# Queries of the last cross attention: the norm as a factor per score row, from f32 squares summed in four quarters of a bank

## The chip, the cores and the metric

The kernel runs on one core of one Trainium2 chip. The metric is the device time of one execution in microseconds. Engines: TensorE (PE; its weight loads PEld), VectorE (DVE), ScalarE (ACT), GpSimd (POOL), and SyncE (SP), whose queue issues most transfers.

## The reference, cut to what matters

Two layers work on x (16 sequences of 32 tokens, 512 wide): a quantised cross attention, a self attention and a feed-forward in the first, and in the second a cross attention, a self attention and a gated feed-forward. The change lies in the second layer's cross attention, with 32 query heads of 128, 8 key heads, and a context of 512 tokens for each of the 16 sequences:

```python
q = (hidden_states @ Wq.T).reshape(bsz, q_len, H, HD).transpose(0, 2, 1, 3)
k = (cross_attention_states @ Wk.T)...   # 8 heads, each repeated for 4 query heads
q = _rmsnorm(q, q_norm_w)                # q * rsqrt(mean(q*q over 128) + 1e-5) * w
k = _rmsnorm(k, k_norm_w)
scores = jnp.einsum('bhqd,bhkd->bhqk', q, k) / np.sqrt(HD) + attention_mask
probs = softmax(scores); out = probs @ v; return out @ Wo.T
```

## The kernel before

The program is written by hand for each engine: each has its own list of instructions, and semaphores (`wait_ge`, `then_inc`) are all that orders them against each other. f32 values are kept as pairs of f16 (a high part and the rest, the low part), and a product of two such values is three f16 products (`split3`, L584 to L586): high by high, high by low, low by high.

**The query stage.** x transposed (512 rows, all 512 tokens as columns) lies as xTh, xTl. For each of the 32 heads SyncE loads 256 KB of Wq (L414); it issues a head's load when VectorE has split the weights that lay in the same slot four heads before (`q_low`). ScalarE makes the high part (L1770), VectorE the low part (L1324), TensorE makes 12 products of 128x128 weights by 512 columns into bank n % 4 (semaphore `q_unit`). The result has the head's 128 dimensions in the rows and the 512 tokens in the columns. Then the norm: ScalarE squares the bank (L1775) and makes the square's high part (L1779), GpSimd its low part (L2052); two products with a matrix of 1/128 (L776, L777) put each token's mean square into every row; ScalarE takes logarithm and exponential of it (L1785, L1787), VectorE multiplies the bank by it and by the factor of its row (`wqk`, L1330), and writes the high part of the result to Qh (L1332), GpSimd the low part to Ql (L2055). TensorE's order is written out: the products of head n, then the norm products of head n - 1. A head's bank may be written again when L1330 of the head four before is done (`q_full`). For heads 4 to 7 ScalarE also makes a piece of the first context's high part (L1803), GpSimd its low part four heads later (L2066). TensorE starts the batches when L1330 of the last head is done:

```python
            qstep(NH, 0, False, True)
            pe.wait_ge(s["q_full"], NH)
```

**The batches.** For each of the 16 sequences there are two periods (`hh`), 32 in all (`e`). A period has eight units of 12 products, four for keys and four for values, each into one of the banks 0, 1, 5, 6 in turn; ScalarE reads each bank out as high part, VectorE as low part (L1369 keys, L1372 values; `u_low`). Behind unit 5 TensorE sums the squares of four key heads (L815) in four quarters of one bank: each product has 32 columns of weights and writes 32 rows; behind units 5 and 7 it makes the scores in the same quarter form (L830), 32 query tokens of four key heads in one bank, and behind units 6 and 7 the product of the previous period's probabilities with the values. VectorE multiplies each bank of scores by the key norm R and by 1/QS (`scaled`, L1384), adds the mask and takes the maximum (L1387); ScalarE takes the exponential. Two banks serve the scores in turn, and the second pair of a period waits for `scaled` of the first.

After the batches come the output projection, the last self attention and the gated feed-forward, which the change does not touch.

Of the kernel before, what the change touches and what calls it, by code (L numbers as in the profile page):

```python
# [38 lines left out]
QS = 64.0  # L39
# [8 lines left out]
CONSTS = 5  # L48
# [12 lines left out]
def build(nc, A, out):  # L61
    ctx = ExitStack()
    with ctx:
# [30 lines left out]
        ones16 = sb("ones16", [P, P], F16)  # L94
        ones32 = sb("ones32", [P, S])
        cosT = sb("cosT", [P, S])
        sinT = sb("sinT", [P, S])
# [79 lines left out]
        taken[0] = 7168  # L177
# [73 lines left out]
        NQ = 4  # L251
        wqr = [view(KC * HD).rearrange("p (c n) -> p c n", c=KC) for _ in range(NQ)]
        wqh = [view(KC * HD, F16).rearrange("p (c n) -> p c n", c=KC) for _ in range(NQ)]
        wql = [view(KC * HD, F16).rearrange("p (c n) -> p c n", c=KC) for _ in range(NQ)]
        kvs = [wqr[2].rearrange("p c n -> p (c n)"), wqr[3].rearrange("p c n -> p (c n)")]
        sqf = [view(N) for _ in range(2)]
        sqh = [view(N, F16) for _ in range(2)]
        sql = [view(N, F16) for _ in range(2)]
        Rq = [view(N) for _ in range(2)]
        qf = [view(N) for _ in range(2)]  # L260
        assert taken[0] < 10240
# [83 lines left out]
        def _(sp):  # L345
# [65 lines left out]
            def load_wq(r, h, wait):  # L411
                if wait is not None:
                    sp.wait_ge(s["q_low"], wait)
                sp.dma_start(wqr[r].rearrange("p c n -> p (c n)").rearrange("p (o n) -> p o n", o=1), A["Wq"][:, bass.ds(h, 1), :]).then_inc(wq_loaded[r], 16)  # L414
# [174 lines left out]
        def _(pe):  # L589
# [45 lines left out]
            def scores(g):  # L635
                pe.wait_ge(s["rope_done"], (g + 1) * (G + 1))
                if after(g, 1):
                    pe.wait_ge(s["t_low"], g)
                else:
                    pe.wait_ge(s["const_loaded"], 64)  # L640
# [121 lines left out]
            def qstep(n, r, unit, norm):  # L762

                if unit:
                    pe.wait_ge(s["q_low"], n + 1)
                    if not isinstance(n, int) or n >= NQ:
                        pe.wait_ge(s["q_full"], n - NQ + 1)
                    for c in range(KC):
                        mm = split3(bank[r][:], wqh[r][:, c, :], wql[r][:, c, :], xTh[:, c, :], xTl[:, c, :], c == 0, c == KC - 1)
                    mm.then_inc(s["q_unit"], 1)  # L770
                if norm:
                    m, rp = n - 1, (r - 1) % 2
                    pe.wait_ge(s["q_sql"], m + 1)
                    if not isinstance(m, int) or m >= 2:
                        pe.wait_ge(s["q_ln"], m - 1)
# [3 lines left out]
            for n in range(NQ):  # L779
                qstep(n, n, True, n > 0)  # L780
            for hq in range(1, NH // NQ):
                for r in range(NQ):
                    qstep(hq * NQ + r, r, True, True)
            qstep(NH, 0, False, True)
            pe.wait_ge(s["q_full"], NH)


            def unit_bank(b, hh, u):
                n = b * 2 * UB + hh * UB + u
                if not isinstance(b, int) or n >= 4:  # L790
                    pe.wait_ge(s["u_low"], n - 3)
                return bank[U_B[u % 4]]
# [18 lines left out]
            def sum_squares(e):  # L811
                pe.wait_ge(s["q_sql"], NH + G * (e + 1))
# [270 lines left out]
        def _(ve):  # L1083
            ve.memset(neghalf[:], -0.5).then_inc(s["const_ready"], 1)
            ve.memset(ones16[:], 1.0).then_inc(s["const_ready"], 1)
            ve.memset(ones32[:], 1.0 / HD).then_inc(s["const_ready"], 1)
# [56 lines left out]
            ve.wait_ge(s["const_loaded"], 64)  # L1143
# [96 lines left out]
            def kv_low(a, lo, hi, n, ho):  # L1240
# [3 lines left out]
                ve.scalar_tensor_tensor(out=lo[:, :, blk], in0=wqr[2 + a], scalar=WS, in1=hi[:, :, blk], op0=ALU.mult, op1=ALU.subtract).then_inc(s["kv_low"], 1)  # L1244
# [73 lines left out]
            ve.wait_ge(s["wqk_step"], 2)  # L1318

            def qstep(n, r, weight, full):  # L1320
                if weight:
                    r2 = (r + 2) % NQ
                    ve.wait_ge(s["q_high"], n + 3)
                    ve.scalar_tensor_tensor(out=wql[r2], in0=wqr[r2], scalar=WS, in1=wqh[r2], op0=ALU.mult, op1=ALU.subtract).then_inc(s["q_low"], 1)  # L1324
                if full:
                    rp = (r - 1) % NQ
                    ve.wait_ge(s["q_root"], n)
                    if not isinstance(n, int) or n - 1 >= 2:
                        ve.wait_ge(s["ql_done"], n - 2)
                    ve.scalar_tensor_tensor(out=qf[rp % 2], in0=bank[rp][:], scalar=wqk[:, 0:1], in1=Rq[rp % 2], op0=ALU.mult, op1=ALU.mult).then_inc(s["q_full"], 1)  # L1330
                    ve.wait_ge(s["q_full"], n)
                    ve.tensor_copy(Qh[:, bass.ds(n - 1, 1)].rearrange("p o b s -> p (o b s)"), qf[rp % 2]).then_inc(s["qh_done"], 1)  # L1332

            qstep(-2, 2, True, False)
            qstep(-1, 3, True, False)
            for n in range(NQ):
                qstep(n, n, True, n > 0)
            for hq in range(1, NH // NQ - 1):
                if hq == 3:
                    ve.wait_ge(s["f_loaded"], 240 + 64)  # L1340
                    ve.tensor_tensor(gzx[0:NG].rearrange("p (m j) -> p m j", j=8), gzp[0:NG].rearrange("p (m o) -> p m o", o=1).to_broadcast([NG, 64, 8]), sh8[0:NG].rearrange("p (o j) -> p o j", o=1).to_broadcast([NG, 64, 8]), ALU.logical_shift_right).then_inc(s["g_znib"], 1)
                if hq == 4:
                    ve.wait_ge(s["g_znib"], 1)
                    ve.tensor_scalar(gzx[0:NG], gzx[0:NG], 15, None, ALU.bitwise_and).then_inc(s["g_znib"], 1)
                if hq == 5:
                    ve.wait_ge(s["g_znib"], 2)
                    ve.tensor_scalar(gzc[0:NG], gzx[0:NG], 1.0, WS, ALU.add, ALU.mult).then_inc(s["g_zc"], 1)
                for r in range(NQ):
                    qstep(hq * NQ + r, r, True, True)
            for n in range(NH - NQ, NH + 1):  # L1350
                qstep(n, n % NQ, n + 2 < NH, True)
# [27 lines left out]
            def soft(e, i):  # L1379
                g0, g1 = 2 * i, 2 * i + 1  # L1380
                m = e * G + g0

                def scaled(g):
                    ve.scalar_tensor_tensor(out=tmp[:, g, :], in0=bank[3 + g % 2][:], scalar=1.0 / QS, in1=R, op0=ALU.mult, op1=ALU.mult).then_inc(s["sc_mul"], 1)  # L1384

# [37 lines left out]
            def batch(b, before, two):  # L1423
                for hh in range(2):
                    e = 2 * b + hh
                    for u in range(UB):
# [10 lines left out]
                        if u == 0 and before and (two or hh == 1):  # L1437
                            out_low4(e - 2, b - 1, hh)
                        if hh == 0 and u == 4:
# [178 lines left out]
        def _(act):  # L1618
# [6 lines left out]
            act.dma_start(ccaus, A["a_caus"]).then_inc(s["const_loaded"], 16)  # L1625

# [102 lines left out]
            def kv_split(a, ho, hi, b0):  # L1729
                act.wait_ge(kv_loaded[a], ho * 16 + 16 + KV_BASE)  # L1730
                nc.scalar.activation(hi[:, :, bass.ds((ho * 2 + a - b0) * HD, HD)], wqr[2 + a], ACT.Copy, scale=WS).then_inc(s["kv_high"], 1)
# [31 lines left out]
            def qstep(n, r, weight, unit, norm):  # L1763
                if weight:
                    r2 = (r + 2) % NQ

                    act.wait_ge(wq_loaded[r2], 16 * ((n + 2) // NQ) + 16 if isinstance(n, int) else (n + (2 - r2)) * (16 // NQ) + 16)
                    if not isinstance(n, int) or n + 2 >= NQ:
                        act.wait_ge(s["q_unit"], n + 2 - NQ + 1)
# [459 lines left out]
```

## Time and profile before

| | |
|---|---|
| median of 3 runs | 1634.9 us (1630.37 to 1635.28) |
| the profiled execution: its time | 1629.91 us |
| its span, first to last instruction | 1628.1 us |
| mean granted clock of TensorE | 0.966 |
| TensorE busy | 1517.6 us, 93% |
| VectorE, ScalarE, GpSimd busy | 1074.9, 927.7, 516.7 us |
| query stage | 383.05 to 492.42 us |
| batches | from 492.42 us, last key squares at 1340.1 us |

A matmul's record is longer than the distance to the next one, since products overlap in the engine; the distance of two starts is what one costs in a stream. An f32 product stands in the records as two.

### The profile page before, as it was taken

To read this page: it belongs to the slowest core of one execution; us is meant where nothing else is said; L and a number is where in the kernel's file an instruction comes from. 1 tells how busy PE (TensorE), PEld (TensorE's weight loads), DVE (VectorE), ACT (ScalarE), POOL (GpSimd) and SP (SyncE) were. 2 spreads that over 40 slices of the span, in tenths; PEclk is the share of its full clock that TensorE was granted. 3 is DMA by queue.
4 is the path that set the end of the run, shared out by engine and by line. 5 is a ranking of instruction groups with operands and counts; after the bars stand their busy time and mean duration, and the time that the engine had idled before them with its cause. 6 is when DMAs were issued, how large, how long until landed. Compare 5 with 4: busy or idle time off the path is not lost.

```text
span 1628.1 us, 28519 instructions
## 1 busy us (share of the span) xinstructions
PE 1517.6 (93%) x11312; PEld 762.8 (47%) x11312; DVE 1074.9 (66%) x1961; ACT 927.7 (57%) x1676; POOL 516.7 (32%) x392
## 2 busy tenths in 40 slices
PE   3599998988999999999999999999999999888699
PEld 1256664443343444444545454545454544455344
DVE  6688986676875766766767676766766675545423
ACT  5567763335895665756575657575757565423311
POOL 1198880003884322322232223222323221101000
PEclk9899998978999999999999999999999999989799
DMA  9645534822232423433343334333433246201032
GB/s 340 217 137 149 156 118 159 287 82 85 74 96 65 98 72 91 102 87 80 84 110 84 81 86 109 87 77 89 100 92 72 72 92 185 97 2 40 14 103 85
DMA packets 210509, 173.21 MB, mean 106 GB/s; under 512 B 145399, under 2 KB 154008, under 8 KB 208200
## 3 DMA queue, kind: packets, MB, share of 16 engines
q1 hardware_dynamic: 209224, 171.32, 37.9%
q8 instruction: 89, 1.46, 0.4%
q14 instruction: 44, 0.36, 0.1%
q10 hardware_dynamic: 1152, 0.08, 0.0%
HBM read 128.06 MB, written 9.73 MB: 85 GB/s over the span
## 4 chain that ended last, share of the span: by engine, by line
PE 78%; DVE 8%; POOL 4%; DMA 4%; issue 3%; ACT 3%; SPq 0%; POOLq 0%; ACTq 0%; DVEq 0%
PE bank L584 23%; PE bank L585 22%; PE bank L586 22%; PE bank L830 5%; DMA area<-in_ctx 3%; PE bank L644 1%; PE bank L815 1%; POOL area L2032 1%; POOL area L2015 1%; DVE area L1118 1%; DVE Ql L1190 1%; POOL area L2052 1%; DVE area L1155 1%; DVE area L1158 1%; ACT area L1646 1%
## 5 line engine op out<-in xcount | busy, mean ns | idle before, releaser
L584 PE MATMUL bank<-area 128*128 128x512 f16 (+2 forms) x1664 | 481.6, 318 | 3.7 <-DVE area L1330 2.2
L585 PE MATMUL bank<-area 128*128 128x512 f16 (+2 forms) x1664 | 483.9, 318 | 0.0
L586 PE MATMUL bank<-area 128*128 128x512 f16 (+2 forms) x1664 | 482.1, 317 | 0.0
L2081 POOL TENSOR_TENSOR area<-area 128x512 f16<-128x512 f32 x128 | 148.6, 1161 | 299.1 <-ACT area L1823 299.1
L584 PEld LDWEIGHTS bank<-area 128*128 128x128 f16 (+1 forms) x1664 | 154.3, 97 | 148.7 <-issue 15.7
L586 PEld LDWEIGHTS bank<-area 128*128 128x128 f16 (+1 forms) x1664 | 154.5, 98 | 121.2 <-issue 0.8
L585 PEld LDWEIGHTS bank<-area 128*128 128x128 f16 (+1 forms) x1664 | 154.5, 98 | 113.8 <-issue 0.6
L1828 ACT ACTIVATE area<-bank 128x512 f16<-128x512 f32 x128 | 76.6, 598 | 220.1 <-PE bank L586 217.7
L1369 DVE SCALAR_TENSOR_TENSOR area<-bank,area 128x512 f16<-128x512 f32 x128 | 88.4, 691 | 164.1 <-ACT area L1824 164.0
L1372 DVE SCALAR_TENSOR_TENSOR area<-bank,area 128x512 f16<-128x512 f32 x128 | 88.1, 688 | 92.5 <-ACT area L1828 92.5
L1822 ACT ACTIVATE area<-bank 128x512 f16<-128x512 f32 x128 | 79.8, 624 | 96.1 <-PE bank L586 96.1
L2085 POOL TENSOR_TENSOR area<-area 128x512 f16<-128x512 f32 x33 | 38.5, 1167 | 282.4 <-ACT area L1861 282.4
L584 PE MATMUL bank<-xTh,area 128*128 128x512 f16 x288 | 112.2, 390 | 5.8 <-DVE area L1324 2.5
L585 PE MATMUL bank<-xTl,area 128*128 128x512 f16 x288 | 111.8, 388 | 0.0
L586 PE MATMUL bank<-xTh,area 128*128 128x512 f16 x288 | 111.7, 388 | 0.0
L2002 POOL TENSOR_TENSOR rstd<-vare,neghalf 128x1 f32<-128x1 f32 x24 | 19.1, 797 | 280.5 <-DVE vare L1056 280.5
L584 PE MATMUL bank<-area,Qh 128*128 128x512 f16 x256 | 100.2, 392 | 4.8 <-DVE Ql L1190 3.3
L585 PE MATMUL bank<-area,Qh 128*128 128x512 f16 x256 | 100.0, 391 | 0.0
L586 PE MATMUL bank<-area,Ql 128*128 128x512 f16 x256 | 99.6, 389 | 0.0
L830 PE MATMUL bank<-area 128*32 128x512 f16 x1536 | 94.5, 380 | 2.1 <-DVE area L1384 1.6
L1846 ACT ACTIVATE area<-area 128x512 f32<-128x512 f32 x128 | 91.5, 725 | 5.5 <-DVE area L1390 5.5
L1384 DVE SCALAR_TENSOR_TENSOR area<-bank,area 128x512 f32<-128x512 f32 x128 | 87.9, 687 | 7.0 <-DVE area L1384 0.5
(229 smaller groups left out, 2883.6 us busy)
## 6 DMA issues: line engine op xcount, KB each, us to landing
area<-in_ctx SPq DMA_DIRECT2D x16, 1024.0 KB, 11.8
xn<-in_ctxT SPq DMA_DIRECT2D x16, 1024.0 KB, 4.9
area<-in_g_q SPq DMA_DIRECT2D x33, 256.0 KB, 2.9
g_pairs<-area SPq DMA_DIRECT2D x33, 256.0 KB, 2.1
Qh<-g_pairs SPq DMA_DIRECT2D x33, 256.0 KB, 2.7
area<-in_qw_q SPq DMA_DIRECT2D x32, 256.0 KB, 2.9
area<-in_scales_q SPq DMA_DIRECT2D x32, 256.0 KB, 4.0
area<-in_qw_o SPq DMA_DIRECT2D x32, 256.0 KB, 3.5
```

The costliest lines, as they stand in the source:

```text
L584: nc.tensor.matmul(ps, lh, rh, start=first, stop=False)
L585: nc.tensor.matmul(ps, lh, rl, start=False, stop=False)
L586: return nc.tensor.matmul(ps, ll, rh, start=False, stop=last)
L830: mm = nc.tensor.matmul(o[j * S:(j + 1) * S, :], lo[:, h, :], ro[:, hh, j, :], start=(p3 == 0), stop=(p3 == 2))
L1369: ve.scalar_tensor_tensor(out=Kl[:, hh, u, :], in0=ps[:], scalar=1.0 / WS, in1=Kh[:, hh, u, :], op0=ALU.mult, op1=ALU.subtract).then_inc(s ...
L1372: ve.scalar_tensor_tensor(out=Vl[:, u - G, o], in0=ps[:], scalar=1.0 / WS, in1=Vh[:, u - G, o], op0=ALU.mult, op1=ALU.subtract).then_inc(s ...
L1384: ve.scalar_tensor_tensor(out=tmp[:, g, :], in0=bank[3 + g % 2][:], scalar=1.0 / QS, in1=R, op0=ALU.mult, op1=ALU.mult).then_inc(s["sc_mul ...
L1822: nc.scalar.activation(ksqh[:, u, :], ps[:], ACT.Square, scale=1.0 / WS).then_inc(s["q_sqh"], 1)
L1828: nc.scalar.activation(Vh[:, u - G, hh * 512:hh * 512 + 512], ps[:], ACT.Copy, scale=1.0 / WS).then_inc(s["u_high"], 1)
L1846: nc.scalar.activation(tmp[:, g, :], tmp[:, g, :], ACT.Exp, bias=nmaxx[:, g:g + 1], accum_out=sumx[:, g:g + 1]).then_inc(s["sc_exp"], 1)
L2081: pool.tensor_tensor(ksql[:, j, :], ksq[j % 2], ksqh[:, j, :], ALU.subtract).then_inc(s["q_sql"], 1)
L2085: pool.tensor_tensor(gl16, gf, gh16, ALU.subtract).then_inc(s["w_low"], 1)
```

## The change

The queries are no longer multiplied by their norm. ScalarE reads a head's bank twice: the square, kept as f32 (`sqf`, eight slots), and the high part of the product with `wqk` (Qh); VectorE reads it once for the low part (Ql, `query_low`). After every fourth head TensorE sums the squares of four heads (`query_squares`): four f32 products with 32 columns of 1/128 (`qones`), each into its quarter of bank 4 or 7, so that row 32 j + s of the bank holds, in each column, the mean square of head j for that column's token. VectorE multiplies by a table that keeps column s in row s (`q_diag`, a new constant input) and sums over it (`query_norm`): 16 numbers per row, one for each sequence. The eight groups fill `rqs`, 128 by 128. In the first batch ScalarE takes logarithm and exponential of all of `rqs` at once, VectorE scales it by 1/QS, and `scaled` then reads its column as the factor per score row in place of the constant. The heads are computed in another order (`qhead`), so that four in a row are those of four key heads that share a bank of scores. The groups for heads 0 to 27 stand behind heads 5, 9, ..., 29, the last one behind the second unit of the first batch. GpSimd has none of the queries' work any more. TensorE's wait for the last head (`q_full`) is gone; the first two units of the batches wait until heads 28 and 29 are read (`ql_done`), and ScalarE's first unit for all 32.

The weights' slots move to 6144 and up in the shared area, `fbias` to 2048; `ones32` goes, `ones16`, `cosT` and `sinT` now lie in `rqs`; ScalarE's queue issues one constant more at the start, and the first layer's scores wait for five constants instead of four.

```diff
-QS = 64.0
+QS = 16.0
@@ queries' buffers @@
+        sqf = [view(N) for _ in range(2 * G)]
+        qones = view(S)
+        qd = view(N).rearrange("p (b s) -> p b s", b=B)
+        SS_B = [4, 7]
+        def qhead(n):
+            return n // 16 * 16 + n % 4 * 4 + n // 4 % 4
@@ TensorE @@
-                if norm:
-                    m, rp = n - 1, (r - 1) % 2
-                    pe.wait_ge(s["q_sql"], m + 1)
-                    nc.tensor.matmul(bank[4 + rp][:], onesm[:], sqh[rp], start=True, stop=False)
-                    nc.tensor.matmul(bank[4 + rp][:], onesm[:], sql[rp], start=False, stop=True).then_inc(s["q_ss"], 1)
-            pe.wait_ge(s["q_full"], NH)
+            def qstep(n):
+                r = n % NQ
+                pe.wait_ge(s["q_low"], n + 1)
+                if n >= NQ:
+                    pe.wait_ge(s["ql_done"], n - NQ + 1)
+                for c in range(KC):
+                    mm = split3(bank[r][:], wqh[r][:, c, :], wql[r][:, c, :], xTh[:, c, :], xTl[:, c, :], c == 0, c == KC - 1)
+                mm.then_inc(s["q_unit"], 1)
+            def query_squares(k):
+                pe.wait_ge(s["q_sq"], G * k + G)
+                pe.wait_ge(s["wqk_step"], 3)
+                if k >= 2:
+                    pe.wait_ge(s["q_full"], k - 1)
+                for j in range(G):
+                    mm = nc.tensor.matmul(bank[SS_B[k % 2]][j * S:(j + 1) * S, :], qones, sqf[k % 2 * G + j], start=True, stop=True)
+                mm.then_inc(s["q_ss"], 1)
+            for n in range(NH):
+                qstep(n)
+                if n % G == 1 and n >= G:
+                    query_squares(n // G - 1)
@@ TensorE, first batch @@
+                elif n < 2:
+                    pe.wait_ge(s["ql_done"], NH - NQ + n + 1)
+                        if e == 0 and u == 1:
+                            query_squares(NH // G - 1)
@@ VectorE @@
-                    ve.scalar_tensor_tensor(out=qf[rp % 2], in0=bank[rp][:], scalar=wqk[:, 0:1], in1=Rq[rp % 2], op0=ALU.mult, op1=ALU.mult).then_inc(s["q_full"], 1)
-                    ve.tensor_copy(Qh[:, bass.ds(n - 1, 1)].rearrange("p o b s -> p (o b s)"), qf[rp % 2]).then_inc(s["qh_done"], 1)
+            ve.memset(qones, 1.0 / HD).then_inc(s["wqk_step"], 1)
+            def query_low(n):
+                h = qhead(n)
+                ve.wait_ge(s["qh_done"], n + 1)
+                ve.scalar_tensor_tensor(out=Ql[:, h].rearrange("p b s -> p (b s)"), in0=bank[n % NQ][:], scalar=wqk[:, 0:1], in1=Qh[:, h].rearrange("p b s -> p (b s)"), op0=ALU.mult, op1=ALU.subtract).then_inc(s["ql_done"], 1)
+            def query_norm(k):
+                ve.wait_ge(s["q_ss"], k + 1)
+                ve.tensor_tensor(qd, bview(SS_B[k % 2], B, S), qdiag[:].rearrange("p (o s) -> p o s", o=1).to_broadcast([P, B, S]), ALU.mult).then_inc(s["q_full"], 1)
+                ve.tensor_reduce(rqs[:, k * B:(k + 1) * B], qd, AX_X, ALU.add).then_inc(s["q_ln"], 1)
@@ VectorE, batches @@
-                    ve.scalar_tensor_tensor(out=tmp[:, g, :], in0=bank[3 + g % 2][:], scalar=1.0 / QS, in1=R, op0=ALU.mult, op1=ALU.mult)
+                    ve.scalar_tensor_tensor(out=tmp[:, g, :], in0=bank[3 + g % 2][:], scalar=rqs[:, col(g)], in1=R, op0=ALU.mult, op1=ALU.mult)
+                        if e == 0 and u == 1:
+                            query_norm(NH // G - 1)
+                        if e == 0 and u == 4:
+                            ve.wait_ge(s["q_root"], 2)
+                            ve.tensor_scalar(rqs[:], rqs[:], 1.0 / QS, 0.0, ALU.mult, ALU.add).then_inc(s["q_root"], 1)
@@ ScalarE @@
+            def query_weight(n):
+                nc.scalar.activation(wqh[n % NQ], wqr[n % NQ], ACT.Copy, scale=WS).then_inc(s["q_high"], 1)
+            def query_high(n):
+                k, slot = n // G, n // G % 2 * G + n % G
+                act.wait_ge(s["q_unit"], n + 1)
+                if k >= 2:
+                    act.wait_ge(s["q_ss"], k - 1)
+                nc.scalar.activation(sqf[slot], bank[n % NQ][:], ACT.Square, scale=1.0 / WS).then_inc(s["q_sq"], 1)
+                nc.scalar.activation(Qh[:, qhead(n)].rearrange("p b s -> p (b s)"), bank[n % NQ][:], ACT.Copy, scale=wqk[:, 0:1]).then_inc(s["qh_done"], 1)
@@ ScalarE, first batch, behind unit 2 @@
+                            act.wait_ge(s["q_ln"], NH // G)
+                            nc.scalar.activation(rqs[:], rqs[:], ACT.Ln, bias=epst[:, 0:1]).then_inc(s["q_root"], 1)
+                            nc.scalar.activation(rqs[:], rqs[:], ACT.Exp, scale=-0.5).then_inc(s["q_root"], 1)
@@ GpSimd @@
-                    pool.tensor_tensor(sql[r % 2], sqf[r % 2], sqh[r % 2], ALU.subtract).then_inc(s["q_sql"], 1)
-                    pool.tensor_tensor(Ql[:, bass.ds(n - 2, 1)].rearrange("p o b s -> p (o b s)"), qf[r % 2], Qh[:, bass.ds(n - 2, 1)].rearrange("p o b s -> p (o b s)"), ALU.subtract).then_inc(s["ql_done"], 1)
```

## Rows read from the trace of the kernel before

**Rows 1.** The page's part 1: engine, busy us (share of the span), instructions.
```profile
PE 1517.6 (93%) x11312; PEld 762.8 (47%) x11312; DVE 1074.9 (66%) x1961; ACT 927.7 (57%) x1676; POOL 516.7 (32%) x392
```

**Rows 2.** Busy time by stretch: each engine, then granted clock, DMA share, GB/s.
```profile
383.05:492.42 109.37, 100.77 (x448) 42.87 (x449) 74.89 (x98) 94.86 (x161) 83.88 (x67) 0.98 0.30 89
492.42:495.80 3.38, 3.38 (x9) 1.20 (x10) 0.41 (x1) 0.00 (x0) 1.15 (x1) 0.51 0.00 0
```

**Rows 3.** Groups of instructions, 383.05 to 492.42: busy us, mean ns, then idle before.
```profile
L585 PE MATMUL bank<-xTl,area 128*128 128x512 f16 x128 | 49.3, 385 | 0.0
...
L2052 POOL TENSOR_TENSOR area<-area 128x512 f16<-128x512 f32 x32 | 42.1, 1315 | 29.2 <-ACT area L1779 29.2
L2055 POOL TENSOR_TENSOR Ql<-area,Qh 128x512 f16<-128x512 f32 x31 | 37.2, 1200 | 0.4 <-DVE Qh L1332 0.4
L1324 DVE SCALAR_TENSOR_TENSOR area<-area 128x512 f16<-128x512 f32 x31 | 27.3, 883 | 5.2 <-ACT area L1770 5.2
...
L1330 DVE SCALAR_TENSOR_TENSOR area<-bank,wqk,area 128x512 f32<-128x512 f32 x32 | 24.0, 750 | 28.1 <-ACT area L1787 28.1
L1785 ACT ACTIVATE area<-bank,epst 128x512 f32<-128x512 f32 x32 | 21.5, 672 | 1.2 <-PE bank L777 0.7
L1779 ACT ACTIVATE area<-area 128x512 f16<-128x512 f32 x32 | 20.2, 630 | 1.0
...
L1775 ACT ACTIVATE area<-bank 128x512 f32<-128x512 f32 x32 | 19.0, 593 | 10.8 <-PE bank L586 10.7
L1770 ACT ACTIVATE area<-area 128x512 f16<-128x512 f32 x29 | 17.8, 613 | 0.0
...
L776 PE MATMUL bank<-area,onesm 128*128 128x512 f16 x32 | 12.3, 383 | 6.4 <-POOL area L2052 6.2
```

**Rows 4.** Timeline of TensorE in one steady head: start us, us.
```profile
459.65 0.38 PE L776 MATMUL bank<-area,onesm 128*128 128x512 f16 x1
...
462.67 0.38 PE L776 MATMUL bank<-area,onesm 128*128 128x512 f16 x1
```

**Rows 5.** Timeline of TensorE, first products and end of the query stage.
```profile
383.05 0.58 PE L584 MATMUL bank<-xTh,area 128*128 128x512 f16 x1 [2.48 <-DVE area L1324]
...
387.34 0.38 PE L584 MATMUL bank<-xTh,area 128*128 128x512 f16 x1
...
487.06 0.38 PE L777 MATMUL bank<-area,onesm 128*128 128x512 f16 x1
...
492.42 0.61 PE L584 MATMUL bank<-area 128*128 128x512 f16 x1 [2.23 <-DVE area L1330]
```

**Rows 6.** f32 products by line (ns min/median/max), and one timeline row of transposes.
```profile
L644 PE MATMUL bank<-area x256: 192/276/402, 101.9 to 250.7; 128*128 128x32 f32 x128
...
L650 PE MATMUL bank<-ident,area x32: 272/273/273, 113.1 to 258.9; 128*128 128x128 f32 x32
...
258.57 0.60 PE L650 MATMUL bank<-ident,area 128*128 128x128 f32 x4
```

**Rows 7.** Timeline of TensorE where it switches to quarters and back.
```profile
509.39 0.38 PE L586 MATMUL bank<-area 128*128 128x512 f16 x1
509.70 0.61 PE L815 MATMUL bank<-area,onesm 128*32 128x512 f16 x8
510.14 1.47 PE L830 MATMUL bank<-area 128*32 128x512 f16 x24
511.54 0.39 PE L584 MATMUL bank<-area 128*128 128x512 f16 x1
```

**Rows 8.** L1384 by line, then timeline around it in a middle period.
```profile
L1384 DVE SCALAR_TENSOR_TENSOR area<-bank,area x128: 678/688/693, 515.6 to 1355.8; 128x512 f32<-128x512 f32 x128
...
755.35 1.48 DVE L1384 SCALAR_TENSOR_TENSOR area<-bank,area 128x512 f32<-128x512 f32 x2
...
757.33 1.48 PE L830 MATMUL bank<-area 128*32 128x512 f16 x24
```

**Rows 9.** DMA of L414 (Wq), by line.
```profile
DMA to landing us min/median/max: 2.6/2.7/5.2
```

More of the change, by code:

```diff
@@ L47 @@
 FILLS = 7
-CONSTS = 5
+CONSTS = 4
 POOL_SIN = (1, 3)
@@ L254, in build @@
         wql = [view(KC * HD, F16).rearrange("p (c n) -> p c n", c=KC) for _ in range(NQ)]
[L255 to L261, printed above, removed]
+        SS_B = [4, 7]
+        def qhead(n):
+            return n // 16 * 16 + n % 4 * 4 + n // 4 % 4
+        assert taken[0] <= 10240
         C_AT, W_AT, SQ_AT, PACK_AT, KV_AT = 10240, WO_AT, SQ_START, PACKED_AT, AREA - 8192
@@ L1334, in _ @@
[L1334 to L1339, printed above, removed]
+            ve.memset(qones, 1.0 / HD).then_inc(s["wqk_step"], 1)
+            def query_weight(n):
+                ve.wait_ge(s["q_high"], n + 1)
+                ve.scalar_tensor_tensor(out=wql[n % NQ], in0=wqr[n % NQ], scalar=WS, in1=wqh[n % NQ], op0=ALU.mult, op1=ALU.subtract).then_inc(s["q_low"], 1)
@@ L1340, in _ @@
+            query_weight(0)
+            query_weight(1)
+            for n in range(NH):
+                if n == 12:
                     ve.wait_ge(s["f_loaded"], 240 + 64)
                     ve.tensor_tensor(gzx[0:NG].rearrange("p (m j) -> p m j", j=8), gzp[0:NG].rearrange("p (m o) -> p m o", o=1).to_broadcast([NG, 64, 8]), sh8[0:NG].rearrange("p (o j) -> p o j", o=1).to_broadcast([NG, 64, 8]), ALU.logical_shift_right).then_inc(s["g_znib"], 1)
-                if hq == 4:
+                if n == 16:
@@ L1343, in _ @@
                     ve.wait_ge(s["g_znib"], 1)
                     ve.tensor_scalar(gzx[0:NG], gzx[0:NG], 15, None, ALU.bitwise_and).then_inc(s["g_znib"], 1)
-                if hq == 5:
+                if n == 20:
                     ve.wait_ge(s["g_znib"], 2)
                     ve.tensor_scalar(gzc[0:NG], gzx[0:NG], 1.0, WS, ALU.add, ALU.mult).then_inc(s["g_zc"], 1)
[L1348 to L1351, printed above, removed]
+                if n + 2 < NH:
+                    query_weight(n + 2)
@@ L1353, in packed_step @@
+                if n % G == 2 and n > G:
+                    query_norm(n // G - 1)
+                query_low(n)
             def packed_step(m, k):
@@ L1803, in _ @@
                 nc.scalar.activation(ch[0][:, c, :], ctxf[:, c, :], ACT.Copy).then_inc(s["c_first"], 1)
-                qstep(NQ + c, c, True, True, True)
-            for hq in range(2, NH // NQ - 1):
-                for r in range(NQ):
-                    qstep(hq * NQ + r, r, True, True, True)
+                query_weight(NQ + c + 2)
+                query_high(NQ + c)
+            for n in range(2 * NQ, NH):
+                if n + 2 < NH:
+                    query_weight(n + 2)
+                query_high(n)
             def unit_high(b, hh, u):
@@ L1825, in unit_high @@
                 else:
-                    if u == G and (not isinstance(b, int) or e >= 2):
+                    if n == G:
+                        act.wait_ge(s["q_ss"], NH // G)
+                    if u == G and e >= 2:
                         act.wait_ge(s["ox_done"], e - 1)
@@ L1888, in batch @@
                             wo_high(EARLY_AT.index((b, hh, u)))
-            for n in range(NH - NQ, NH + 1):
-                qstep(n, n % NQ, n + 2 < NH, n < NH, True)
             batch(0, 0, False, False, True)
@@ L2059, in ctx_low @@
                 pool.tensor_tensor(cl[par], ctxf[:], ch[par], ALU.subtract).then_inc(s["c_low"], 1)
-            for n in range(NQ):
-                qstep(n, n, True, n >= 2)
-            for c in range(KC):
-                qstep(NQ + c, c, True, True)
             for c in range(KC):
```

120 lines of the change are left out of this document (39 added, 81 removed).

## The prediction

> **What bounds the kernel now.** I read the page first: TensorE is busy 93% of the span [rows 1], so a change counts where it lets TensorE's products start earlier. The stage that the change rewrites, the queries of the last cross attention, runs from its first product at 383.05 us to the first key product of the batches at 492.42 us: 109.4 us [rows 2, 5]. The view of busy time by stretch shows TensorE at 100.8 of these, but the duration of a product in the records (about 380 ns) is longer than the distance between two starts. The timeline of a steady head gives that distance: from one norm product (L776) to the next 14 products pass in 462.67 - 459.65 = 3.02 us, 0.2157 us each [rows 4]. The stage holds 3 x 128 projection products and 2 x 32 norm products [rows 3], 448 x 0.2157 = 96.6 us, so 12.8 us of the stage are no product work. The reader should see three pieces in the rows. The first head takes 4.29 us instead of 2.59 [rows 5], at the half clock. The last product of the stage (the L777 that belongs to head 30) starts at 487.06, and from there the stage waits for the last head's square, split, norm, logarithm, exponential and scaling, until 492.42 [rows 5]: 5.36 us for 0.65 us of products. The rest, 12.8 - 1.7 - 4.7 = 6.4 us, is waits inside the heads; the idle time before L776 (6.4 us in all, part of it in the tail), released by GpSimd's L2052, is where the rows show most of it [rows 3].
>
> No engine is far from the pace. Per head ScalarE has five instructions of 613, 593, 630, 672 and 630 ns (the last, L1787, is like L1779), 3.14 us [rows 3]; GpSimd two of 1315 and 1200 ns, plus four pieces of context; TensorE 3.02 us. That is why taking work from one alone would not do much, and why this change has to be followed on all of them.
>
> After the stage TensorE runs the batches. Their first products come after the long wait and at a granted clock of 0.51: nine starts in 3.38 us [rows 2], so eight distances that at 0.2157 would be 1.73 us; 1.65 us are lost.
>
> **What the change takes away.** Per head: both norm products (L776, L777), ScalarE's split of the square (L1779), logarithm and exponential (L1785, L1787), GpSimd's two subtractions (L2052, L2055) and VectorE's 750 ns product and the cast behind it. What stays or comes per head: ScalarE 613 (weight) + 593 (square) + one copy from the bank with the factor, priced like the square at 593: 1.80 us. VectorE: weight split, mean 883 ns with its long cases, and one product from the bank into Ql, priced by L1330 at 750: 1.63 us; every fourth head two more of one 128x512 pass each, by the same row 1.5 us, 0.4 per head. GpSimd: only the four context pieces. All are under TensorE's 12 x 0.2157 = 2.59 us, with 0.5 us or more to spare; heads 4 to 7 add a 613 ns context piece on ScalarE, 2.41 us, still under. So TensorE sets the pace everywhere.
>
> Is anything behind TensorE late? Head n+4 reuses a bank: it needs the square and the copy on ScalarE (1.2 us after the product's end) and the product on VectorE (0.75), some 2 us, while three heads (7.8 us) pass. The weights of head n+3 are split after head n's copy: 1.2 + 0.6 + 0.75 + 0.9 = 3.5 us against 5.2. A Wq load of 256 KB lands 2.7 us after its issue, 5.2 at most [rows 9]; it is issued when the split four heads before is done, several heads ahead. None of these waits binds, so I cost them at nothing; the cover is gone if a head's chain on ScalarE and VectorE grows by 1.7 us. The order of the heads only changes which rows of Wq a load of the same size reads. The extra constant load on ScalarE's queue, the one memset fewer and the wait for five constants instead of four are at the program's start, in front of nothing that this stage waits for: nothing. The new memset of qones stands ahead of the first weight split, on the path: below nothing it can't be, above it is under the 750 ns of a whole 512-wide product for 32 columns; I take 0.1.
>
> The time of TensorE without the squares: 4.29 + 31 x 2.59 = 84.5 us instead of 109.4, 24.9 less. The batches then start without a wait (units 0 and 1 need heads 28 and 29 read out, units 2 and 3 use other banks), so the 1.65 us of the half clock go too. The last head's tail moves beside the first units: its copy and its product on VectorE take 2 us, the first unit 2.6, so ScalarE's wait for all 32 costs nothing. Together 24.9 + 1.65 - 0.1 = **26.4 us** gained before the new squares are paid.
>
> **What the new squares cost.** Eight groups of four f32 products, 128x32 weights by 128x512, each into a quarter of the bank's rows. Seven lie between the heads, the eighth behind the second unit of the first batch; all on TensorE's path. The trace has no f32 product of this width; three things bound it.
>
> How long one streams: f32 products stand in the records twice (L644: 256 records [rows 6]; the code has 16 for each of 8 groups, 128). So one is two passes. f32 transposes of 128 columns follow each other in (0.60 - 0.273) / 3 = 0.109 us [rows 6], so 512 columns take at most 0.436 us per pass; f16 ones take 0.2157, the lower bound. I take 0.436, since it is the f32 row. The Trainium skill (FP8 and Floating Point Precision, TensorE Precision Notes) says that true fp32 is four passes through the array: an estimate of 4 x 0.2157 = 0.863 us for a product where the rows give at most 0.872; the sum by it would be -7.6 instead of -7.4.
>
> How they overlap: the f16 squares of the keys (L815) are eight products in quarters, ordered by half and then by quarter, and take 510.14 - 509.70 = 0.44 us, two distances instead of eight: the four quarters run together, and the second of a quarter waits for the first [rows 7]. In the new group the two passes of one quarter stand one behind the other, before the next quarter's. If products start in order, the second pass of quarter 0 starts at 0.436, quarter 1 with it, its second pass at 0.872, and so on: five steps instead of two, 2.18 us.
>
> The switch between whole width and quarters: 509.70 - 509.39 - 0.216 = 0.09 into it, and 511.54 - 510.14 - 6 x 0.2157 = 0.11 out of it [rows 7]; 0.2 a group.
>
> A group is 2.38 us, eight are 19.0. **Sum: 19.0 - 26.4 = -7.4 us.** The bounds of a group: two passes of 0.2157 and the switch, 0.63, up to eight of 0.436 and the switch, 3.69.
>
> **In the batches.** VectorE's `scaled` (128 of them) reads its factor per row instead of a constant. L1384 takes 688 ns; L1330, the same shape with a factor per row, 750 [rows 3, 8]. That is 0.06 us each. In a period the two end at 755.35 + 1.48 = 756.83, the products that wait for them start at 757.33 [rows 8]: 0.5 us of cover against 0.12. Nothing; without cover four in each of 32 periods are 8 us. Logarithm and exponential of 128 columns, once, and a small scaling in the first batch are under one 672 ns pass each and four units ahead of their use.
>
> **The rivals.**
> (a) The quarters overlap fully, passes and all: 2 x 0.436 + 0.2 = 1.07 us a group, 8.6 in all, -17.8 us, 1617.1. For it: f16 quarters do [rows 7]. Against it: in those rows the same quarter's second product waited, and here it stands in front of the next quarter. The staircase at the shorter pass (5 x 0.2157 + 0.2 = 1.28, -16.2) ends beside it. The Trainium skill (TensorEngine Tiling (Array Packing), Key Properties) has different tiles run their weight loads and products in parallel; by that rule it is this case.
> (b) f32 products don't overlap at all: 3.69 us a group, 29.5 in all, +3.1 us, 1638.0, slower. For it: no row shows two f32 products side by side. Against it: the quarters are the same ones that overlap in f16. It decides from 26.4 / 8 = 3.3 us a group.
> (c) The factor per row lands on the path of each period: -7.4 + 8.1 = +0.7, 1635.6. Against it: the 0.5 us of cover.
> (d) The staircase, -7.4.
>
> **How the numbers follow.** The profiled execution took 1629.9 us, 1.8 more than its span; against it the sum gives 1622.5. It lies 5.0 under the median of the three runs, 1634.9, of which the fastest is 1630.4; carried to the median the forecast is 1627.5. Chances: (d) 0.58, its own range 1623 to 1631; (a) with the short pass 0.20; (b) 0.12; (c) 0.07; something unseen that costs more 0.03. The range goes from under (a) to close under (b): 1615 to 1636. A change of 0.3%, 4.9 us, is about what these runs can tell from none. Faster by more: (a) and nine tenths of (d), 0.73. Within: most of (b) and (c) and the weak end of (d), 0.20. Slower by more: 0.07.
>
> **What the changed profile would show.** The stage from its first product to the first key product is near 101 us [(a) 92, (b) 110]; heads follow each other in 2.59 us without idle but for the groups, one distance of about 2.4 + 0.2 us in four heads; ScalarE idles some 0.7 us a head, GpSimd nearly all the stage; there is no half clock at the first batch. The prediction is wrong if the f32 records of a group start otherwise than as five steps, if one pass is not 0.43 us, if TensorE waits for ScalarE or VectorE inside a head, or if the periods of the batches lengthen.

## The result, and the profile after

The changed kernel takes 1613.7 us (median of 4 runs, 1611.7 to 1615.1), the kernel before 1633.7 beside it (4 runs): a ratio of 0.988, 95% interval 0.986 to 0.990. The forecast was 1627.5 with a range from 1615 to 1636: the right sign, but 1.3 us below the range, and the 7.4 us of gain that it named are less than half of the 20.0 measured. Timed again (4 more runs) the ratio was 0.989, 0.987 to 0.991.

The page of the changed kernel, its span, busy times and the chain that ended last:

```profile
span 1613.3 us, 28269 instructions
...
PE 1512.1 (94%) x11312; PEld 759.1 (47%) x11312; DVE 1064.6 (66%) x1946; ACT 888.4 (55%) x1614; POOL 436.9 (27%) x328
...
PE 79%; DVE 8%; DMA 4%; issue 3%; ACT 3%; POOL 2%; SPq 0%; POOLq 0%; ACTq 0%; DVEq 0%
```

Its profiled execution took 1615.1 us. The stretches of the query stage and of the first products of the batches, as in [rows 2]:

```profile
383.20:475.34 92.14, 92.14 (x441) 38.42 (x441) 54.46 (x79) 53.50 (x95) 4.62 (x4) 0.98 0.35 105
475.34:480.00 4.66, 4.66 (x23) 2.16 (x22) 1.01 (x2) 2.75 (x5) 0.71 (x1) 1.00 0.00 0
```

The stage takes 92.1 us instead of 109.4, and the first batch starts at the full clock (1.00 where it was 0.51). TensorE's first and last products of the stage, as in [rows 5]:

```profile
383.20 0.58 PE L590 MATMUL bank<-xTh,area 128*128 128x512 f16 x1 [2.49 <-DVE area L1330]
...
387.33 0.38 PE L590 MATMUL bank<-xTh,area 128*128 128x512 f16 x1
...
475.12 0.38 PE L592 MATMUL bank<-xTh,area 128*128 128x512 f16 x1
475.34 0.38 PE L590 MATMUL bank<-area 128*128 128x512 f16 x1
```

The last product of head 31 starts at 475.12 and the first key product 0.22 us behind it, the distance inside a stream; before, the first key product started 5.36 us behind the last product that had no tail to wait for. The first head still takes 4.13 us (4.29 before), since its first products start 0.38 to 0.43 us apart, at the half clock, and only the last four follow in 0.22. The groups of instructions of the stage, as in [rows 3]:

```profile
L590 PE MATMUL bank<-xTh,area 128*128 128x512 f16 x128 | 49.3, 385 | 2.5 <-DVE area L1330 2.5
...
L1335 DVE SCALAR_TENSOR_TENSOR Ql<-bank,wqk,Qh 128x512 f16<-128x512 f32 x31 | 23.3, 751 | 35.9 <-ACT Qh L1796 35.8
L1330 DVE SCALAR_TENSOR_TENSOR area<-area 128x512 f16<-128x512 f32 x31 | 23.2, 752 | 1.1 <-ACT area L1788 1.1
L1796 ACT ACTIVATE Qh<-bank,wqk 128x512 f16<-128x512 f32 x31 | 21.1, 681 | 0.0
L1795 ACT ACTIVATE area<-bank 128x512 f32<-128x512 f32 x31 | 18.5, 597 | 37.6 <-PE bank L592 37.6
L1788 ACT ACTIVATE area<-area 128x512 f16<-128x512 f32 x29 | 18.3, 630 | 0.0
...
L783 PE MATMUL bank<-area 128*32 128x512 f32 x56 | 7.5, 605 | 0.0
L1343 DVE TENSOR_REDUCE rqs<-area 128x16 f32<-128x512 f32 x7 | 4.8, 687 | 0.2
L1341 DVE TENSOR_TENSOR area<-bank,qdiag 128x512 f32<-128x512 f32 x7 | 4.8, 683 | 0.0
L2072 POOL TENSOR_TENSOR area<-xn,area 128x512 f16<-128x512 f32 x4 | 4.6, 1155 | 23.6 <-ACT area L1814 23.6
```

ScalarE now has 597 + 681 + 630 ns a head, VectorE 751 + 752, GpSimd only the four context pieces, and ScalarE's idle time is ended by TensorE (37.6 us before L1795). TensorE is held up nowhere inside the stage: its first line has 2.5 us of idle in all, at the start, and the groups of squares follow each other in 11.46 us (400.38, 411.84, ...), which is four heads of 2.59 and one group. The new squares, a group of four f32 products; the first three rows are the timeline across the group, the last is the timeline of 400.37 to 400.40 alone:

```profile
400.07 0.38 PE L592 MATMUL bank<-xTh,area 128*128 128x512 f16 x1
400.38 1.06 PE L783 MATMUL bank<-area 128*32 128x512 f32 x8
401.38 0.39 PE L590 MATMUL bank<-xTh,area 128*128 128x512 f16 x1
...
400.38 0.64 PE L783 MATMUL bank<-area 128*32 128x512 f32 x4
```

From the last whole-width product to the next one 1.31 us pass, so a group costs 1.31 - 0.22 = **1.09 us** and not the 2.38 forecast. There are eight records, two for each product; four of them start at once. The line of `scaled` in all periods, as in [rows 8]:

```profile
L1398 DVE SCALAR_TENSOR_TENSOR area<-bank,rqs,area x128: 741/748/753, 498.0 to 1338.1; 128x512 f32<-128x512 f32 x128
```

The mean of one is 748 ns instead of 688, as costed.

### The profile page after: what moved, and what is told of

Same layout as the page of the kernel before. It is cut to its first block, busy times and chain, and to the rows that moved or that the text cites. A ratio compares the mean times of both kernels' runs of the same rounds, so it can differ in the third digit from the quotient of the medians.

```text
span 1613.3 us, 28269 instructions
## 1 busy us (share of the span) xinstructions
PE 1512.1 (94%) x11312; PEld 759.1 (47%) x11312; DVE 1064.6 (66%) x1946; ACT 888.4 (55%) x1614; POOL 436.9 (27%) x328
## 4 chain that ended last, share of the span: by engine, by line
PE 79%; DVE 8%; DMA 4%; issue 3%; ACT 3%; POOL 2%; SPq 0%; POOLq 0%; ACTq 0%; DVEq 0%
PE bank L590 24%; PE bank L592 23%; PE bank L591 23%; PE bank L836 5%; DMA area<-in_ctx 3%; PE bank L650 1%; PE bank L821 1%; POOL area L2050 1%; POOL area L2033 1%; DVE area L1125 1%; DVE Ql L1197 1%; DVE area L1162 1%; DVE area L1165 1%; ACT area L1667 1%; PE bank L783 0%
## 5 line engine op out<-in xcount | busy, mean ns | idle before, releaser
L1398 DVE SCALAR_TENSOR_TENSOR area<-bank,rqs,area 128x512 f32<-128x512 f32 x128 | 95.7, 747 | 7.3 <-DVE area L1398 0.5
```

## The experiments

Times are medians; "against before" is the ratio to runs of the kernel before on the same chip in the same hours. Differences to the changed kernel are taken against its repetition, **again**, 1612.0 us, ratio 0.9887 (0.9866 to 0.9908). The ratios are of means, so they can differ a little from the quotient of the medians. With few runs of each, a difference of 2 us between two timings is within their scatter; each profile therefore gives a second measure, free of what comes behind the batches: the time from the stage's first weight split to the last `scaled`, called the long stretch below. It is 973.6 us before, 955.7 in the changed kernel and 955.5 in again.

The cuts show only the lines that matter. In two_quarters, same_quarter and no_squares VectorE also clears banks 4 and 7 once and TensorE waits for that. These three and constant_factor leave something out and so compute something else than the reference.

> The changed kernel unaltered, timed again. By the profile of the changed kernel the first batch starts 17.1 us earlier and the last scores end 17.7 us earlier; the first timing gave 20.0 us. Theory A (all of the gain comes from the query stage): the ratio lies at 0.989 to 0.990, 16 to 18 us. Rival B (something outside the stage gains as well): 0.987 to 0.988 again, 20 us or more.

There is no edit. The ratio leaves 1.13% of 1630, 18.4 us, as the gain: between the two bounds that were set, and its interval holds both, so the timing does not decide between them. In its profile the long stretch is 18.1 us shorter than before, against 17.9 in the first one, so nothing speaks for a gain outside the stage and the first batch.

**two_quarters.**
```diff
-                for j in range(G):
+                for j in range(2):
                     mm = nc.tensor.matmul(bank[SS_B[k % 2]][j * S:(j + 1) * S, :], qones, sqf[k % 2 * G + j], start=True, stop=True)
```


> Leaves out two of the four f32 square products of each group (quarters 2 and 3 hold zeros, so the factors of half the rows are not the reference's); VectorE clears two banks once. Theory P (first passes of all quarters run together, then all second passes, 2 steps of 0.436): the group stays at 1.09 us, and its four records start two and two, 0.45 apart. Rival Q (both passes of one product run together, two quarters at a time): the four records start together and a group takes 0.65 us, 3.5 us less in all. The staircase that was forecast would give 3 steps, 1.5 us.

The timeline of TensorE across a group, and last the timeline of 400.49 to 400.52 alone:

```profile
400.19 0.38 PE L592 MATMUL bank<-xTh,area 128*128 128x512 f16 x1
400.50 1.05 PE L783 MATMUL bank<-area 128*32 128x512 f32 x4
401.49 0.39 PE L590 MATMUL bank<-xTh,area 128*128 128x512 f16 x1
...
400.50 0.62 PE L783 MATMUL bank<-area 128*32 128x512 f32 x2
```

Half of the products, and the group still costs 401.49 - 400.19 - 0.22 = 1.08 us. Two records start first, the other two later. Theory P holds: each product is two passes one behind the other, and all quarters go through them side by side. Rival Q would have given 0.65, the staircase 1.5. (There is one run only, so its time is not used.)

**same_quarter.**
```diff
-                    mm = nc.tensor.matmul(bank[SS_B[k % 2]][j * S:(j + 1) * S, :], qones, sqf[k % 2 * G + j], start=True, stop=True)
+                    mm = nc.tensor.matmul(bank[SS_B[k % 2]][0:S, :], qones, sqf[k % 2 * G + j], start=True, stop=True)
```


> All four f32 square products of a group write the same quarter of the bank (three quarters hold zeros, so the factors of three rows in four are not the reference's); VectorE clears two banks once. Theory P: products in one quarter go one behind the other, 8 passes of 0.436 us, 3.5 us plus the switch, 3.7 a group, 20.9 us more in all than the changed kernel, about 1635 us, no gain over the kernel before. Rival Q (both passes together): 4 steps, 1.9 us a group, 6.8 us more in all.

```profile
398.46 0.38 PE L592 MATMUL bank<-xTh,area 128*128 128x512 f16 x1
398.77 3.62 PE L783 MATMUL bank<-area 128*32 128x512 f32 x8
402.32 0.39 PE L590 MATMUL bank<-xTh,area 128*128 128x512 f16 x1
```

402.32 - 398.46 - 0.22 = 3.64 us: eight passes of 0.43 us and the switch. The long stretch is 976.4 us, 20.9 more than in again, as theory P has it. The kernel took 1634.5 us, 22.5 more than the repetition, ratio 1.002 (1.001 to 1.004) against before: without the overlap of the quarters the whole change gains nothing. This is rival (b) of the prediction, made real, and its price was right (2.8 us more than before in the long stretch, 3.1 forecast); it is the case that did not occur.

**pairs_f16.** The staircase was read off the f16 key squares, so it was tested on them.
```diff
-                for p2, sq in enumerate((ksqh, ksql)):
-                    for j in range(G):
+                for j in range(G):
+                    for p2, sq in enumerate((ksqh, ksql)):
```


> The eight f16 key square products of each period ordered by quarter and then by half, instead of by half and then by quarter: two products of the same quarter stand one behind the other in the program. Theory S (products start in program order, so the second of a quarter holds back the next quarter): five steps of 0.216 instead of two, 0.65 us more in each of 32 periods, 20.7 us in all. Rival T (the engine lets products of other quarters pass or runs the pair otherwise, as the f32 records suggest): no change.

The timeline of TensorE at the first group of key squares, up to 490.9 and then up to 491.3:

```profile
490.76 0.41 PE L821 MATMUL bank<-area,onesm 128*32 128x512 f16 x4
...
490.76 0.62 PE L821 MATMUL bank<-area,onesm 128*32 128x512 f16 x8
491.20 0.40 PE L836 MATMUL bank<-area 128*32 128x512 f16 x4
```

Four products start at once and the scores start at 491.20, 0.44 us behind the first square, exactly as in [rows 7], although the program now names both halves of quarter 0 first. The time is 1613.3 us, ratio 0.990 (0.988 to 0.992), and the long stretch 955.9 us against 955.5; the forecast of the staircase, 20.7 us more, is out. A product that has to wait for its own quarter does not hold back the products of other quarters that stand behind it.

**squares_twice.**
```diff
-                for j in range(G):
+                for j in list(range(G)) * 2:
```


> Each group of four f32 square products is issued twice (the result is the same). Theory P (two steps of 0.436 us for four quarters): 0.87 us more a group, the switch is not paid again, 7.0 us more in all than the changed kernel. Rival R (the timed cost of the groups is lower than the trace says, since leaving the squares out gained only 4 us when timed): 4 to 5 us more.

```profile
400.44 0.38 PE L592 MATMUL bank<-xTh,area 128*128 128x512 f16 x1
400.75 1.92 PE L783 MATMUL bank<-area 128*32 128x512 f32 x16
402.61 0.39 PE L590 MATMUL bank<-xTh,area 128*128 128x512 f16 x1
```

402.61 - 400.44 - 0.22 = 1.95 us, 0.86 more than one group: the eight products cost four steps. The long stretch is 7.1 us longer than in the repetition (962.6 against 955.5), as theory P has it. Timed it was 1621.9 us, ratio 0.994 (0.993 to 0.996), 9 to 10 us more; the two intervals together reach down to about 3.5 and hold the 7, and rival R's 4 to 5 as well, so it is the profile that decides.

**no_squares.**
```diff
-                for j in range(G):
-                    mm = nc.tensor.matmul(bank[SS_B[k % 2]][j * S:(j + 1) * S, :], qones, sqf[k % 2 * G + j], start=True, stop=True)
+                mm = nc.tensor.matmul(bank[SS_B[k % 2]][0:S, 0:8], onesm[:, 0:S], onesm[:, 0:8], start=True, stop=True)
```


> Each group of four f32 square products replaced by one f16 product of 8 columns in one quarter (the query norms are left out, so the scores' factors are not the reference's); VectorE clears two banks once. Theory: a group costs two passes and two switches, 1.09 us; the switches (0.2) stay and the passes go, so 0.8 us less a group, 6 to 7 us in all. Rival: the groups cost nearly nothing since something else paces the stage: under 2 us.

The kernel took 1607.8 us, 4.2 less than the repetition, ratio 0.986 (0.985 to 0.988). The long stretch is 6.6 us shorter (948.9 against 955.5), as the theory has it, and by it the rival, under 2 us, is out. The timing alone could not say so: the intervals of the two ratios overlap.

**wait_for_last.**
```diff
             pe.wait_ge(s["kv_low"], 2 * NKV)
+            pe.wait_ge(s["ql_done"], NH)
             batch(0, 0, False)
```


> TensorE waits for VectorE's last query product before the batches, as the kernel before did. Theory: TensorE stands still for ScalarE's square and copy and VectorE's product, about 2 us after the last product's end, and the granted clock stays full because the pause is short: 1.5 to 2.5 us more. Rival: the pause brings the half clock back as before, 1.65 us on top: 3.5 to 4 us more.

TensorE's last product of the stage and the first of the batches, then the busy times of the 3.4 us behind them (the granted clock stands before the last two numbers):

```profile
475.04 0.38 PE L592 MATMUL bank<-xTh,area 128*128 128x512 f16 x1
477.52 0.38 PE L590 MATMUL bank<-area 128*128 128x512 f16 x1 [2.10 <-issue]
...
478.42 0.63 PE L591 MATMUL bank<-area 128*128 128x512 f16 x1
478.85 0.63 PE L592 MATMUL bank<-area 128*128 128x512 f16 x1
...
478.40:481.80 3.40, 3.40 (x10) 1.23 (x9) 0.00 (x0) 0.00 (x0) 0.00 (x0) 0.51 0.00 0
```

The pause is 477.52 - 475.04 - 0.22 = 2.26 us as forecast. The first products behind it still start 0.22 us apart, but from 478.42 on it is 0.43: the granted clock fell to 0.51 for 3.4 us all the same. The rival was right: the first read of a key bank on ScalarE comes 3.9 us later than in the changed kernel (99.6 us behind the first weight split against 95.7), and the long stretch is 959.4 us, 3.9 more than in again. The time is 1617.4 us, 5.4 more, ratio 0.992 (0.991 to 0.994), which is more than either named; the intervals hold the 3.9.

**constant_factor.**
```diff
-                    ve.scalar_tensor_tensor(out=tmp[:, g, :], in0=bank[3 + g % 2][:], scalar=rqs[:, col(g)], in1=R, op0=ALU.mult, op1=ALU.mult).then_inc(s["sc_mul"], 1)
+                    ve.scalar_tensor_tensor(out=tmp[:, g, :], in0=bank[3 + g % 2][:], scalar=1.0 / QS, in1=R, op0=ALU.mult, op1=ALU.mult).then_inc(s["sc_mul"], 1)
```


> VectorE's scaling of the scores multiplies by the constant 1/QS instead of the factor per row (the query norms are left out of the scores). Theory: the 60 ns of each of 128 instructions were covered: no change within 1.5 us. Rival: the factor lies on the path of each period: up to 8 us less.

The kernel took 1611.8 us, 0.2 less, ratio 0.988 (0.987 to 0.990), and the long stretch is 955.3 us, again 0.2 less: the 60 ns are covered. Rival (c) is out.

**tail_alone.** One part of the change in the kernel before:
```diff
-            qstep(NH, 0, False, True)
-            pe.wait_ge(s["q_full"], NH)
...
                     pe.wait_ge(s["u_low"], n - 3)
+                elif n < 2:
+                    pe.wait_ge(s["q_full"], NH - NQ + n + 1)
+                else:
+                    pe.wait_ge(s["q_ln"], NH)
...
+                        if e == 0 and u == 0:
+                            qstep(NH, 0, False, True)
```


> The kernel before with one part of the change: TensorE does not wait for the last head before the batches; the last head's norm products stand behind the first key unit. Theory: the tail of 4.7 us and the half clock at the first batch (1.65 us) go, minus at most 1 us since ScalarE still waits for the whole tail before it reads the first unit: 5 to 6 us less than before. Rival: that wait of ScalarE passes on to TensorE at the fifth unit: under 3 us less.

```profile
484.58 0.38 PE L777 MATMUL bank<-area,onesm 128*128 128x512 f16 x1
484.80 0.38 PE L584 MATMUL bank<-area 128*128 128x512 f16 x1
...
487.17 0.38 PE L586 MATMUL bank<-area 128*128 128x512 f16 x1
487.38 0.38 PE L776 MATMUL bank<-area,onesm 128*128 128x512 f16 x1
```

The first key product starts at 484.80 behind the norm of head 30, and the norm of head 31 follows it in the stream at 487.38; there is no pause and no half clock. The kernel took 1624.7 us against 1630.5, ratio 0.9966 (0.9955 to 0.9977): 5.5 us by the ratio (3.7 to 7.3), as forecast. The long stretch is 966.9 us, 6.7 less than before.

**pieces_on_vector.** The other suspected part, again in the kernel before: the four pieces of L2066 on VectorE instead of GpSimd.
```diff
-                mm = pool.tensor_tensor(cl[0][:, c, :], ctxf[:, c, :], ch[0][:, c, :], ALU.subtract)
...
+                    if hq == 2:
+                        ve.wait_ge(s["c_first"], CONSTS + len(POOL_SIN) * NKV + r + 1)
+                        mm = ve.tensor_tensor(cl[0][:, r, :], ctxf[:, r, :], ch[0][:, r, :], ALU.subtract)
```


> The kernel before with the four context pieces of GpSimd (beside heads 8 to 11) on VectorE. Theory: in this stretch GpSimd's three instructions (1315, 1200 and 1540 ns) paced the heads at 3.98 us; without the third the heads go back to about 3.1 us, 3 to 4 us less in all. Rival: VectorE's queue or ScalarE's 3.14 us a head take over at once: under 1.5 us less.

The kernel took 1627.9 us against 1630.8, ratio 0.9989 (0.9977 to 1.0001): a gain of 1.8 us by the ratio (up to 3.8, down to none), and of 0.9 in the profile's stage (109.3 us from the first weight split to the first key product instead of 110.2). The norm products of successive heads, first in the kernel before, then in this run:

```profile
412.57 0.39 PE L776 MATMUL bank<-area,onesm 128*128 128x512 f16 x1 [0.23 <-POOL area L2052]
416.55 0.39 PE L776 MATMUL bank<-area,onesm 128*128 128x512 f16 x1 [0.78 <-POOL area L2052]
...
412.30 0.38 PE L776 MATMUL bank<-area,onesm 128*128 128x512 f16 x1
415.43 0.38 PE L776 MATMUL bank<-area,onesm 128*128 128x512 f16 x1
419.86 0.38 PE L776 MATMUL bank<-area,onesm 128*128 128x512 f16 x1
```

Before, the heads beside GpSimd's pieces are 3.98 us apart, four times. Here the first two distances in their place are 3.03 and 3.13 us, the next three 4.43, 3.47 and 4.25. VectorE's timeline of two of these heads:

```profile
410.54 0.68 DVE L1351 TENSOR_TENSOR area<-xn,area 128x512 f16<-128x512 f32 x1
411.14 1.64 DVE L1324 SCALAR_TENSOR_TENSOR area<-area 128x512 f16<-128x512 f32 x1
...
414.00 1.64 DVE L1351 TENSOR_TENSOR area<-xn,area 128x512 f16<-128x512 f32 x1
415.56 1.64 DVE L1324 SCALAR_TENSOR_TENSOR area<-area 128x512 f16<-128x512 f32 x1
```

Two f32 operations on SBUF, L1351 (the piece) and L1324, take 0.68 us or 1.64 us each. With two of them a head VectorE has no idle time left from 410.0 to 429.4. So my theory held for two heads and then fell: GpSimd had paced them, but the piece was not taken away, it was moved, and VectorE then held the heads up: TensorE's first products of the later heads wait up to 1.2 us for L1324. What the heads would take without the piece at all, this run does not show.

## Why the prediction was wrong

**The step that failed** is "if products start in order ... five steps instead of two": the overlap of the quarters in a group. It was read as if the program's order bound the starts of all quarters. [rows 7] showed only that a quarter's second product waits for its first; it came in an order (half, then quarter) in which the two readings give the same picture. pairs_f16 tells them apart, and two_quarters and same_quarter show it for f32: the group is two steps in its quarters, and two more for each further product of the same quarter (four in squares_twice, eight in same_quarter). The term was 8 x 2.38 = 19.0 us; it measures 8 x 1.09 = 8.7. With it the sum is 8.7 - 26.4 = -17.7 us, rival (a) of the prediction, to which I had given 0.20. Its stage, 92 us, is what the profile has. Its 17.8 us are also what the long stretch lost, 17.9 and 18.1 us. Its time, 1617.1, is still 3.4 us above the measured median: 1.2 of these come from the base, since the forecast started from a median of 1634.9 us and the kernel before was 1633.7 beside the changed one; the other 2.2 are the difference of the gains, 20.0 and 17.8. The Trainium skill (TensorEngine Tiling (Array Packing), Key Properties) says that different tiles can run weight loads and matmuls in parallel; these rows agree with it, and it should have weighed more than my reading of an order that no row separated.

**The pass.** 0.436 us was an upper bound taken as the value; same_quarter gives (3.64 - 0.2) / 8 = 0.43. Two passes a product and the switch of 0.2 us also held. (Two slips in the working, without consequence: the sum by four times 0.2157 comes to -7.5 and not -7.6, and rival (c) has 8.1 us for 128 x 0.062 = 7.9.)

**The 26.4 us gained.** Right as a sum: the stage without its seven groups is 92.1 - 7.6 = 84.5 us, the number of the prediction. It has three large parts: the 64 norm products that left TensorE (64 x 0.2157 = 13.8 us), the tail with the half clock behind it (6.35 us; tail_alone alone gives 5.5 timed and 6.7 in the long stretch), and the waits inside the heads (6.4 us). Only the second was tried by itself. The memset, priced at 0.1 us, did not show: from VectorE's making of `wqk` to TensorE's first product it is 1.21 us before (381.84 to 383.05) and 1.22 after (381.98 to 383.20). ScalarE's copy from the bank, priced at 593 ns, takes 681, which makes ScalarE 1.91 us a head, still under 2.59. That no chain on ScalarE or VectorE would bind held in the profile: no idle stands before TensorE inside a head.

**The waits inside the heads**, 6.4 us, the prediction put mostly to GpSimd, whose L2052 ends them. The distances of L776 in the kernel before say more: they are 3.02 to 3.04 us in most heads, 3.42 in three where ScalarE has a context piece as its sixth instruction and no idle time, 3.98 in the four where GpSimd has its piece, and 3.47 in the next. So nearly all of the waits stand beside the context pieces, and ScalarE made a part of them. Elsewhere ScalarE's five instructions just fit beside TensorE's 3.02 us, while GpSimd's two (1315 and 1200 ns) leave 0.5 us. The sum did not need the split, since the change takes work from all of them at once.

**Where 18 or 20 us come from.** In the first pair of profiles the stage is 17.2 us shorter (109.4 to 92.1); the first batch adds the 1.65 of the half clock and pays the eighth group, 1.09, which makes 17.8. At the first and the last `scaled` 17.6 and 17.7 us are there (498.0 and 1338.1 us against 515.6 and 1355.8), with a first weight split that came 0.2 us later. Behind it two stretches of the same work, before and in the repetition:

```profile
1355.80:1628.10 272.30, 238.65 (x2275) 122.06 (x2273) 120.20 (x237) 84.80 (x148) 16.38 (x21) 0.92 0.25 73
```

```profile
1335.60:1609.60 274.00, 240.50 (x2271) 122.37 (x2269) 120.26 (x237) 84.98 (x148) 16.20 (x21) 0.91 0.25 74
```

They hold nearly the same work, and the changed kernel's takes 1.7 us longer, at granted clocks of 0.92 and 0.91. The whole spans differ by 14.8 us (1628.1 and 1613.3) and by 17.6 (1610.5); the repetition had also reached the stage 2.1 us earlier (first weight split at 380.1 instead of 382.2), with no edit that could do it. This part stops and starts TensorE many times, and how much of it runs at the lower clock differs from kernel to kernel; no experiment varied that alone. The two timings, 20.0 and 18.4 us, hold 17.7 in their intervals; whether the two further microseconds of the first are more than scatter stays open. The kernel before speaks for scatter: it had a median of 1633.7 us in the 4 runs of the first timing, and of 1630.4 to 1630.8 in the 13 to 17 runs beside each experiment. These two microseconds, and the 1.2 us by which the base was lower than the forecast's, put the result outside the range, whose lower end stood only 2 us under rival (a). That part is luck of the draw; the size of the gain is not.

## What to carry to other kernels

In these runs products in different quarters of the array's columns each waited for their own quarter alone, in f16 (0.44 us for eight in either order) and in f32: cost such a group by its longest quarter, not by its order. An f32 product of 128x32 by 512 was two passes of 0.43 us, and four side by side took 1.09 us with the switch. The f16 pairs of [rows 7] would be 0.44 + 0.2 = 0.64 us a group by the same rows, 0.45 less, but they need a split on ScalarE (630 ns a head) and one on GpSimd (1315 ns); which is the better choice was not tried. When engines stand close behind each other, an instruction moved from one to the next buys little: GpSimd's piece on VectorE gave 1.8 us, within its interval nothing. And a row explains an order only if another order would look different.

## What was not expected

- After a pause of TensorE of 2.26 us the granted clock fell to 0.51 for 3.4 us, 0.9 us after the products had started again (wait_for_last); before, 5.36 us with 0.65 us of products in them did the same.
- VectorE's f32 operation on two SBUF operands (L1324) takes 0.68 us in some heads and 1.64 in others. In the kernel before six of the stage take 1.64 us or more, four of them in a row where GpSimd is busy without a pause (413.8 to 426 us); in the changed kernel, with GpSimd nearly idle, none takes more than 1.23 us, and the mean falls from 883 to 752 ns. That GpSimd's work is the cause was not tried by itself.
